# A routed two-layer network on one core: layouts made on the host, expert 0's weights split in quarters beside the shared layers, expert 2's weights loaded earlier

## The chip, the core and the metric

The kernel runs on one core of a Trainium2 chip. Its time is device microseconds from launch to end. It was timed before the change as the median of three runs.

## The reference

2048 tokens of 256 features pass a shared two-layer network whose last 64 output features come from one of 16 weight sets, chosen for each of the two batches. Then each token goes to the two best of 8 experts, and the result is added to the input.

```python
def cond(x, indices, fc1_w, fc1_b, fc2_w, fc2_b, experts_w, experts_b):      # x is 2 x 1024 x 256
    h = gelu(einsum('bnd,hd->bnh', x, fc1_w) + fc1_b)                        # 256 -> 1024, exact gelu
    shared = einsum('bnh,sh->bns', h, fc2_w) + fc2_b                         # 1024 -> 192
    expert_x = einsum('bnh,bph->bnp', h, experts_w[indices]) + experts_b[indices][:, None]   # 1024 -> 64
    return concatenate([shared, expert_x], axis=-1)

def ffn(xt, Wg, W1, b1, W2, b2):
    S = sigmoid(xt @ Wg)
    G, I = top_k(S, 2)
    h = gelu(einsum('nd,edf->enf', xt, W1) + b1[:, None])                    # tanh gelu, 256 -> 1024, 8 experts
    y = einsum('enf,efd->end', h, W2) + b2[:, None]                          # 1024 -> 256
    return einsum('ne,end->nd', combine(G, I), y)

out = x + ffn(cond(x, ...), ...)
```

## The kernel before

All engines run programs of their own that are written out by hand, with semaphores between them. To keep float32 accuracy, every operand of a large product is held as a high part (rounded, made by ScalarE) and a low part (the rest, made by VectorE as a subtraction); a product is three passes, high by high, high by low and low by high (`SPLITS`, L453).

The shared layers take the tokens in eight units of 256. In unit v, TensorE works through eight chunks of 128 hidden features: `stage1` (L463) makes chunk c of the first layer, six products; ScalarE applies gelu (L777) and writes the high part (L783), VectorE the low part (`lo_h`, L935). Second-layer products (`stage2`, L474) run one unit behind: in unit v the chunks of unit v - 1 alternate with `stage1`. In unit 0 there is no second layer yet, so its place is free. `between(c)` (L557) puts other work of TensorE between the chunks.

What the products need is turned on TensorE first. Weights lie row by row in memory, so fc1 (16 tiles), fc2 with the chosen weight set (24 tiles) and the biases are loaded into the buffers of the experts' raw weights (`wraw`), turned by products with the identity (`turn_setup`, L502; L521; L605), and split from PSUM by ScalarE (`setup_hi`, L808) and VectorE (`setup_lo`, L1028). Each x tile is turned in the unit ahead of its own, four products (`turn_x`, L483), and split by `hi_x` (L772) and `lo_x` (L930). The router's weights are folded through the second layer: `fold_router` (L529) and `fold_bias` (L537) on TensorE, then `fold_sum` (L1041 to L1044) and `fold_lo` (L1050) on VectorE with `logit_hi` (L822) on ScalarE between. Unit 1's first second-layer product waits for them.

After a unit, VectorE reads the logits (`cond_logits`, L943) and rows (`cond_rows`, L958), two units later chooses the two experts (`route_choose`, L970 to L977), and GpSimd scatters the rows into a table in memory, by expert (L415). Ahead of the scatters GpSimd splits the first expert's weights, in two passes (`split_first`, L399 and L404).

SyncE issues most loads in one order (L263 to L318). A load of an x tile waits until the tile before has been turned (`wait_past(sp, tr_done, v)`); expert weights follow in the order `load_raw(0, 0)`, the copy of x to the output, `b2bc`, `load_raw(1, 0)`, `load_raw(0, 1)`, `load_raw(1, 1)`. ScalarE's own queue brings itok, the biases and wg (L748 to L756).

When all units are routed, SyncE fills the tails of the expert regions (L324), loads expert units (L332), and in `during(e)` (L347) loads expert e + 2's weights ahead of the x rows of expert e's units. `load_raw` (L280) waits until the buffer is free and the load before has landed. TensorE runs a loop over units (L727) with one body for each number of tiles (L731 to L736), so its branches depend on the routing; ScalarE and VectorE split the next expert's weights between the chunks (L866, L1196, L1202).

## Time and profile before

| what | us |
|---|---|
| median of three runs | 405.25 (404.57 to 405.29) |
| the profiled execution | 407.69 |
| its span, first to last instruction | 406.0 |
| TensorE busy in it | 365.5 |
| ScalarE, VectorE, GpSimd busy | 244.2, 229.6, 119.8 |

The profile is one execution. PE stands for TensorE's products, PEld for its weight loads, DVE for VectorE, ACT for ScalarE, POOL for GpSimd, SP for SyncE; a q behind an engine is its sequencer. L463 is a line of the kernel before. The granted clock is that of TensorE, 1.00 for 2.4 GHz and 0.50 for 1.2 GHz.

### The profile page before, as it was taken

How to read it: one execution, taken by the hardware profiler on the slowest of the kernel's cores; microseconds unless marked ns; L12 is line 12 of the kernel's file. 1: busy time of each engine (PE TensorE's matmuls, PEld its weight loads, DVE VectorE, ACT ScalarE, POOL GpSimd, SP SyncE). 2: the span in 40 equal slices, each digit the busy share in tenths (PEclk: the TensorE clock that was granted, in tenths of full speed). 3: DMA queues.
4: the chain of work that ended last, by engine and by line, in shares of the span. 5: the costliest groups of instructions: out<-in, count | busy, mean ns of one | idle time of the engine just before them, and what ended most of it. 6: DMA issues, size and time to landing. Idle time of an engine off the chain costs nothing.

```text
span 406.0 us, 11466 instructions
## 1 busy us (share of the span) xinstructions
PE 365.5 (90%) x2995; PEld 359.0 (88%) x2996; DVE 229.6 (57%) x630; ACT 244.2 (60%) x524; POOL 119.8 (29%) x108
## 2 busy tenths in 40 slices
PE   6999989999987687399999699999999999999970
PEld 5999989999987687399999599999999999999960
DVE  3363775555656446356677755557655545567530
ACT  3555656656641067367779766678766666777520
POOL 2070642233334200043050443113433112305251
PEclk9689999999999899599999999999999999999995
DMA  7992315221112675942467773225832223303042
GB/s 225 322 358 60 116 38 163 63 80 54 55 41 88 195 212 158 337 79 53 138 148 222 158 193 64 38 41 143 209 66 53 41 38 66 66 0 39 3 50 26
DMA packets 33353, 45.66 MB, mean 112 GB/s; under 512 B 2762, under 2 KB 29714, under 8 KB 33170
## 3 DMA queue, kind: packets, MB, share of 16 engines
q1 hardware_dynamic: 25072, 35.28, 27.3%
q0 software_dynamic: 7584, 9.85, 15.2%
q10 hardware_dynamic: 674, 0.24, 0.5%
q8 instruction: 12, 0.20, 0.2%
q14 instruction: 11, 0.09, 0.1%
HBM read 31.87 MB, written 15.59 MB: 117 GB/s over the span
## 4 chain that ended last, share of the span: by engine, by line
PE 75%; DMA 6%; DVE 5%; issue 4%; ACT 2%; SPq 2%; ACTq 2%; POOL 1%; POOLq 0%; DVEq 0%
PE hps L637 24%; PE yps L645 22%; PE yps L474 11%; PE hps L463 11%; PE xps L483 4%; DMA raw<-in_L_ffn_W 3%; DMA wg_sb<-in_L_ffn_Wg 2%; ACT g L874 1%; DMA expert_rows<-fill 1%; PE rL L529 1%; POOL out_rows L446 1%; PE yps L502 1%; SPq L323 1%; SPq L324 0%; DVE same L972 0%
## 5 line engine op out<-in xcount | busy, mean ns | idle before, releaser
L935 DVE TENSOR_TENSOR hT<-g,hT 128x256 fp32r<-128x256 f32 (+1 forms) x200 | 91.9, 463 | 105.8 <-ACT hT L877 69.6
L637 PE MATMUL hps<-xT,w1s 128*128 (+1 forms) x816 | 135.2, 301 | 14.6 <-issue 7.3
L637 PEld LDWEIGHTS hps<-xT,w1s 128*128 128x128 f32 x816 | 115.7, 191 | 18.0 <-issue 16.0
L645 PE MATMUL yps<-w2s,hT 128*128 (+1 forms) x888 | 128.2, 283 | 0.5 <-DVE hT L935 0.5
L430 POOL DMA_INDIRECT out_rows<-ysb,yidx x39 | 65.0, 1666 | 188.5 <-DVE ysb L1155 181.2
L645 PEld LDWEIGHTS yps<-w2s,hT 128*128 128x128 f32 x888 | 116.6, 190 | 0.7 <-DVE hT L935 0.7
L874 ACT ACTIVATE g<-hps,biasT 128x256 f32<-128x256 f32 (+1 forms) x136 | 68.5, 503 | 54.0 <-PE hps L637 48.6
L877 ACT ACTIVATE hT<-g 128x256 fp32r<-128x256 f32 (+1 forms) x136 | 61.1, 449 | 4.3
L474 PE MATMUL yps<-fc2T,hT 128*128 (+1 forms) x384 | 57.1, 290 | 1.3 <-DVE rows L958 1.3
L463 PE MATMUL hps<-xT,fc1T 128*128 128x256 f32 x384 | 58.1, 292 | 0.1
L463 PEld LDWEIGHTS hps<-xT,fc1T 128*128 128x128 f32 x384 | 52.2, 199 | 0.4 <-ACT g L777 0.4
L474 PEld LDWEIGHTS yps<-fc2T,hT 128*128 128x128 f32 x384 | 50.4, 190 | 1.7 <-issue 1.7
L415 POOL DMA_INDIRECT expert_rows<-rows,idx x32 | 31.6, 988 | 51.6 <-DVE fillpos L1000 44.0
L783 ACT ACTIVATE hT<-g 128x256 fp32r<-128x256 f32 x64 | 26.6, 417 | 23.2 <-PE yps L474 23.2
L777 ACT ACTIVATE g<-hps,biasT 128x256 f32<-128x256 f32 x64 | 30.3, 473 | 13.3 <-PE hps L463 12.8
L1202 DVE TENSOR_TENSOR w2s<-raw,w2s (+1 forms) x28 | 19.4, 691 | 16.0 <-ACT w2s L866 14.9
L866 ACT ACTIVATE w2s<-raw x28 | 17.7, 631 | 10.6 <-issue 5.2
L1196 DVE TENSOR_TENSOR w1s<-raw,w1s 128x512 fp32r<-128x512 f32 x28 | 19.3, 691 | 6.5 <-ACT w1s L866 2.9
L483 PE MATMUL xps<-ident,xu 128*128 128x128 f32 x134 | 20.7, 292 | 0.1
L588 PE MATMUL yps<-ones 128*128 128x128 bf16 x136 | 16.5, 234 | 4.3 <-issue 3.1
L1186 DVE TENSOR_TENSOR xT<-xps,xT 128x384 f32 (+1 forms) x32 | 17.7, 554 | 0.1
L866 ACT ACTIVATE w1s<-raw 128x512 fp32r x28 | 17.5, 626 | 0.3 <-issue 0.2
(135 smaller groups left out, 249.5 us busy)
## 6 DMA issues: line engine op xcount, KB each, us to landing
raw<-in_L_ffn_W SPq DMA_DIRECT2D x16, 1024.0 KB, 5.0
xu<-expert_rows SPq DMA_DIRECT2D x17, 397.5 KB
expert_rows<-fill SPq DMA_DIRECT2D x8, 397.5 KB, 5.1
xu<-in_x SPq DMA_DIRECT2D x8, 256.0 KB
raw<-in_L_cond_fc_w SPq DMA_DIRECT2D x3, 512.0 KB, 7.0
b2bc<-in_L_ffn_b SPq DMA_DIRECT2D x1, 1024.0 KB, 11.7
out_rows<-ysb,yidx POOLq DMA_INDIRECT x39
raw<-in_L_cond_fc_w SPq DMA_DIRECT2D x2, 256.0 KB, 7.5
```

The costliest lines, as they stand in the source:

```text
L415: pool.indirect_dma_start(xs[:, :], bass.IndirectOffsetOnAxis(ap=idx[q][:, k, j:j + 1], axis=0), xrow[q][:, j, :], None).then_inc(scattere ...
L430: pool.indirect_dma_start(out[:, :], bass.IndirectOffsetOnAxis(ap=yidx[:, j:j + 1], axis=0), ysb[:, j, :], None, compute_op=ALU.add).then_ ...
L463: mm = nc.tensor.matmul(hps[:, c % 2, 0:n_rows], w[:, a, k, c * P:(c + 1) * P], cols(b, k), start=(n == 0), stop=(n == 3 * KD - 1))
L474: mm = nc.tensor.matmul(yps[:, j, 0:width], hT[:, a, c, j * P:(j + 1) * P], w(b, c), start=(c == 0 and n == 0), stop=(c == C - 1 and n == 2))
L483: mm = nc.tensor.transpose(xps[:, k, j * P:(j + 1) * P], xu[:, j, k * P:(k + 1) * P], ident[:, :])
L637: mm = nc.tensor.matmul(hps[:, c % 2, 0:n_rows], w1s[:, a, k, c * P:(c + 1) * P], xT[:, bass.ds(v % 2, 1), b, k, 0:n_rows], start=(n == 0) ...
L645: mm = nc.tensor.matmul(yps[:, j, 0:D], hT[:, a, c, j * P:(j + 1) * P], w2s[:, bass.ds(slot, 1), b, c, :], start=(c == 0 and n == 0), stop ...
L777: nc.scalar.activation(g[:, c, 0:n_rows], hps[:, c % 2, 0:n_rows], func, bias=bias).then_inc(gelu_done, 1)
L866: nc.scalar.activation(dst, src, ACT.Copy).then_inc(w_hi[m], 1)
L874: nc.scalar.activation(g[:, c, 0:n_rows], hps[:, c % 2, 0:n_rows], ACT.Gelu_apprx_tanh, bias=biasT[:, bass.ds(e * C + (C + c), 1)]).then_i ...
L877: nc.scalar.activation(hT[:, 0, c, 0:n_rows], g[:, c, 0:n_rows], ACT.Copy).then_inc(hhi_done, 1)
L935: nc.vector.tensor_tensor(hT[:, 1, c, 0:n_rows], g[:, c, 0:n_rows], hT[:, 0, c, 0:n_rows].bitcast(F32), ALU.subtract).then_inc(hsplit_done, 1)
```

## The change

The host hands over five more arrays: x, fc1, fc2 and the weight sets turned, and all biases as columns. The kernel loads them in the layout that the products want. The transposes of the shared part and their splits from PSUM are gone; the splits now read the loaded tiles. fc1 comes in four quarters, each split as it lands, and TensorE's unit 0 starts with the first quarter. Five bursts of ten products with ones, whose results nobody reads, stand beside the first chunks of unit 0, and the run of such products ahead of it grows from 24 to 56. fc2 is still loaded row by row as well, for the folding of the router.

GpSimd's split of expert 0's weights is gone: in units 2 to 5 ScalarE and VectorE split a quarter of each of the two matrices. Expert 2's weights are loaded beside x tiles 6 and 7, so `during(0)` loads none. The loops over units on ScalarE, VectorE and (for the scatters) GpSimd are written out.

```diff
 @block.sync
             def load_x(v):
-                wait_past(sp, tr_done, v)
-                sp.dma_start(xu[:, 0:J, 0:D],
-                             x_rows[bass.ds(v * UNIT, UNIT)].rearrange("(j p) d -> p j d", p=P)
-                             ).then_inc(x_landed, 16)
+                wait_past(sp, xlo_done, v)
+                sp.dma_start(xcols, x_turned[bass.ds(v, 1)].rearrange("a p j d -> p (a j) d")).then_inc(x_landed, 16)
...
+            load_fc1(0)
             load_x(0)
+            for g in range(1, C // 2):
+                load_fc1(g)
             sp.dma_start(fc2raw[:, 0, :], fc2_w[0:P, :]).then_inc(fc2_landed[0], 16)
             sp.wait_ge(tok_landed, 16)
...
+            load_fold(0)
+            load_x(1)
+            sp.dma_start(fc2t[:, :, :], fc2_turned[:, :, :]).then_inc(fc2t_landed, 16)
+            load_exp(0)
+            for b in range(B):
+                sp.dma_start(cbx[SHARED - P:P, b:b + 1], exp_b[bass.ds(which[b], 1), :].rearrange("a q -> q a")
+                             ).then_inc(cbx_landed, 16)
+            load_fold(1)
+            load_exp(1)
...
-            sp.wait_ge(set_tr, 2 * KD)
+            sp.wait_ge(set_lo, C // 2)
             load_raw(0, 0)
+            load_x(2)
+            sp.wait_ge(fold_mm, 7)
+            load_raw(0, 1)
+            load_x(3)
             sp.dma_start(out[0:N], x_rows).then_inc(out_set, 16)
...
             sp.dma_start(b2bc[:, :, :], b2.partition_broadcast(P)).then_inc(b2_landed, 16)
+            load_x(4)
+            sp.wait_ge(set_lo, C // 2 + 6)
             load_raw(1, 0)
+            load_x(5)
+            load_raw(1, 1)
+            for v in range(6, NV):
+                load_x(v)
+                load_raw(2, v - 6)
...
             def during(e):
-                for m in range(2):
-                    load_raw(e + 2, m)
+                if not isinstance(e, int):
+                    for m in range(2):
+                        load_raw(e + 2, m)
                 with sp.Fori(lo + 2, hi + 2) as i:
                     load_unit(i)
-            with sp.Fori(0, E - 2) as e:
+            during(0)
+            with sp.Fori(1, E - 2) as e:
                 during(e)
 @block.gpsimd
-            split_first(0)
-            split_first(1)
 @block.tensor
+                if isinstance(v, int) and v == 0 and c % 2 == 0:
+                    pe.wait_ge(set_lo, c // 2 + 1)
...
                 def between(c):
+                    if not back and c < 5:
+                        idle_products(10, 1)
                     if route and c == 5:
                         route_places(v - 2)
+                    if not back and 5 <= c < 7:
+                        fold_router(c - 5, 0)
+                        fold_router(c - 5, 1)
+                    if not back and c == 7:
+                        fold_bias()
                     if c == LAG and not route and back:
+                        pe.wait_ge(set_lo, C // 2 + 4)
                         pe.wait_ge(fold_ready, 1)
+                    if not route and back and 5 <= c < 7:
+                        fold_router(2, c - 5)
...
-                    if c == 3 and not last:
-                        turn_x(v + 1)
...
-            keep_clock(3)
+            keep_clock(7)
 @block.scalar
-            act.dma_start(brow[0:C, :], fc1_b.rearrange("(c p) -> c p", p=P)).then_inc(small_landed, 16)
-            act.dma_start(brow[C:C + E * C, :], b1.rearrange("e (c p) -> (e c) p", p=P)).then_inc(small_landed, 16)
-            for k in range(KD):
-                act.dma_start(wg_sb[:, k, :], wg[k * P:(k + 1) * P, :]).then_inc(small_landed, 16)
+            act.dma_start(biasT[:, :], bias_turned[:, :]).then_inc(small_landed, 16)
+            act.dma_start(wg_sb[:, :, :], wg.rearrange("(k p) e -> p k e", p=P)).then_inc(small_landed, 16)
...
+            fc1_hi(0)
+            hi_x(0, 0)
+            fc1_hi(1)
+            act.wait_ge(small_landed, 32)
...
+                    if isinstance(v, int) and v == 0:
+                        if c in (1, 3):
+                            fc1_hi(2 + c // 2)
+                        if c == 7:
+                            fc2_hi(0)
+                            fc2_hi(1)
+                    if isinstance(v, int) and v == 1 and c == 1:
+                        logit_hi(0)
...
+                    if 2 <= v < NV - 2 and c in (0, 5):
+                        split_first_hi(c // 5, v - 2)
 @block.vector
+            def fc2_lo(n):
...
+                    nc.vector.tensor_scalar(fc2_part(0, n), fc2_raw(n), 1.0, 0.0, ALU.mult, ALU.add).then_inc(set2_hi, 1)
+                    dve.wait_ge(set2_hi, n - 1)
+                nc.vector.tensor_tensor(fc2_part(1, n), fc2_raw(n), fc2_part(0, n).bitcast(F32), ALU.subtract
+                                        ).then_inc(set_lo, 1)
+            def spread_bias():
+                dve.wait_ge(small_landed, 32)
+                dve.wait_ge(cbx_landed, 16 * B)
...
+                nc.vector.tensor_copy(cbT[half:P, :, 1, :], cbx[half:P, :].unsqueeze(2).broadcast_to([P - half, B, P])
+                                      ).then_inc(bias_ready, 1)
...
+                    if isinstance(v, int) and v == 0:
+                        if c in (0, 3):
+                            fc1_lo(2 + c // 3)
+                        if c in (5, 6):
+                            fc2_lo(c - 3)
+                        if c == 6:
+                            spread_bias()
+                        if c == 7:
+                            fc2_lo(0)
+                            fc2_lo(1)
+                            fold_sum(0)
+                    if isinstance(v, int) and v == 1:
+                        if c == 0:
+                            fold_lo(0)
+                        if c in (2, 5):
+                            fc2_lo(4 + c // 5)
+                        if c == 7:
+                            fold_sum(1)
...
+                    if 2 <= v < NV - 2 and c in (0, 7):
+                        split_first_lo(c // 7, v - 2)
 def kernel(**inputs):
+    laid_out("x_turned", np.asarray(inputs["x"]).reshape(-1, UNIT, d // P, P).transpose(0, 3, 2, 1))
+    laid_out("fc1_turned", np.asarray(fc1).reshape(hid, d // P, P).transpose(2, 1, 0))
+    laid_out("fc2_turned", np.asarray(fc2).reshape(shared, hid // P, P).transpose(2, 1, 0))
+    laid_out("exp_turned", np.asarray(part).reshape(part.shape[0], part.shape[1], hid // P, P).transpose(0, 3, 2, 1))
...
```

## Rows read from the trace of the kernel before

**Rows 1.** The page, parts 1 and 4: busy us, and the chain's shares

```profile
PE 365.5 (90%) x2995; PEld 359.0 (88%) x2996; DVE 229.6 (57%) x630; ACT 244.2 (60%) x524; POOL 119.8 (29%) x108
PE 75%; DMA 6%; DVE 5%; issue 4%; ACT 2%; SPq 2%; ACTq 2%; POOL 1%; POOLq 0%; DVEq 0%
```

**Rows 2.** The chain in order of time, the start: start us, us, what

```profile
3.10 7.85 DMA wg_sb<-in_L_ffn_Wg
25.75 0.91 PE rL L537 x8
27.87 1.65 PE hps L463 x6
29.52 1.17 PE yps L474 x6
31.39 0.44 PE yps L502 x4
35.58 0.79 PE rL L529 x8
43.13 1.42 PE hps L463 x12
```

**Rows 3.** Windows, the start: length, busy us by engine, clock, DMA share, GB/s

```profile
0.00:3.40 3.40, 2.23 (x22) 2.27 (x24) 0.53 (x3) 1.50 (x3) 2.54 (x18) 1.00 0.35 116
3.40:9.90 6.50, 3.94 (x25) 3.33 (x23) 2.67 (x14) 2.01 (x4) 0.21 (x1) 1.00 0.97 285
9.90:16.70 6.80, 5.82 (x29) 5.71 (x28) 1.71 (x3) 2.78 (x8) 0.00 (x0) 0.50 1.03 265
```

**Rows 4.** Windows: unit 2, a later unit, the last unit with both layers

```profile
41.67:55.58 13.91, 12.48 (x107) 12.26 (x107) 11.91 (x31) 7.69 (x19) 7.90 (x8) 1.00 0.21 65
92.64:104.76 12.12, 12.12 (x108) 12.08 (x107) 7.09 (x30) 7.63 (x18) 4.03 (x4) 1.00 0.13 47
104.76:116.42 11.66, 11.66 (x103) 11.62 (x103) 6.55 (x29) 7.25 (x17) 4.02 (x4) 1.00 0.14 47
```

**Rows 5.** Timeline: start us, us, instruction, idle time before and its releaser

```profile
46.95 5.19 POOL L404 TENSOR_TENSOR w2s<-raw,w2s 128x512 fp32r<-128x512 f32 x4
47.04 1.37 DVE L971 TENSOR_TENSOR same<-z 128x128 f32<-128x128 f32 x1
52.22 0.18 PE L489 MATMUL rL<-chosen,ones 128*128 128x8 bf16 x1 [1.43 <-DVE chosen L977]
...
119.67 0.28 DVE L971 TENSOR_TENSOR same<-z 128x128 f32<-128x128 f32 x1
```

**Rows 6.** Costs: groups by line, timeline (L588, L1155), waits of DVE

```profile
L935 DVE TENSOR_TENSOR hT<-g,hT 128x256 fp32r<-128x256 f32 (+1 forms) x200 | 91.9, 463 | 105.8 <-ACT hT L877 69.6
L1196 DVE TENSOR_TENSOR w1s<-raw,w1s 128x512 fp32r<-128x512 f32 x28 | 19.3, 691 | 6.5 <-ACT w1s L866 2.9
...
146.00 0.62 PE L588 MATMUL yps<-ones 128*128 128x128 bf16 x8
...
172.72 0.35 DVE L1155 TENSOR_SCALAR ysb<-rows,meta 128x256 f32<-128x256 f32 x1
...
DVE z L943 <- PE yps L474: 7.4, 6, 1.5
```

**Rows 7.** Expert 0 to 1: chain, timelines of SP, ACT, PE, branches (ns min/median/max)

```profile
158.21 7.85 DMA raw<-in_L_ffn_W
...
162.87 0.39 SPq L292 DMA_DIRECT2D raw<-in_L_ffn_W  x1
...
166.31 0.63 ACT L866 ACTIVATE w2s<-raw  x1 [4.81 <-DMA raw<-in_L_ffn_W]
169.39 1.65 PE L637 MATMUL hps<-xT,w1s 128*128 x6 [6.83 <-issue]
...
L731 PEldq COMPARE_BRANCH  x22: 68/168/1704, 147.9 to 341.8; - x22
L733 PEldq COMPARE_BRANCH  x2: 169/2813/5457, 162.8 to 231.0; - x2
```

More of the change, by code:

```diff
@@ L33, with adaln_ffn @@
 LOGIT_MAX, LOGIT_MIN = 16.64, -88.73
-def adaln_ffn(nc, x, itok, fc1_w, fc1_b, fc2_w, fc2_b, exp_w, exp_b, wg, w1, b1, w2, b2, out):
+def adaln_ffn(nc, x, itok, fc1_w, fc1_b, fc2_w, fc2_b, exp_w, exp_b, wg, w1, b1, w2, b2,
+              x_turned, fc1_turned, fc2_turned, exp_turned, bias_turned, out):
     B, L, D = x.shape
@@ L275, in _ @@
+            load_fold(0)
[7 more added lines that the diff above has]
+            load_exp(1)
+            for b in range(B):
                 sp.dma_start(cbias[:, b, SHARED:D],
[L276 removed]
+                             exp_b[bass.ds(which[b], 1), :].rearrange("a q -> (a q)").partition_broadcast(P)
@@ L416, in scatter @@
                                                 xrow[q][:, j, :], None).then_inc(scattered[q], 16)
-            with pool.Fori(0, NV, 2) as v:
+            for v in range(0, NV, 2):
                 for q in range(2):
@@ L847, in _ @@
             cond_unit(1, 1, route=False)
-            with act.Fori(2, NV - 2, 2) as v:
-                for q in range(2):
-                    cond_unit(v + q, q)
+            cond_unit(2, 0)
+            cond_unit(3, 1)
+            for v in range(4, NV - 2):
+                cond_unit(v, v % 2)
             cond_unit(NV - 2, 0)
@@ L1081, in _ @@
             cond_unit(3, 1)
-            with dve.Fori(4, NV - 2, 2) as v:
-                for q in range(2):
-                    cond_unit(v + q, q)
+            for v in range(4, NV - 2):
+                cond_unit(v, v % 2)
             cond_unit(NV - 2, 0)
```

311 lines of the change are left out of this document (135 added, 176 removed).

## The prediction

> **What bounds the kernel now.** I read the page first. TensorE is busy 90% of the span and the chain that ended last is 75% PE [rows 1], so a gain must come from PE work that leaves the program or from stretches in which PE stands or runs slowly. The chain in order of time shows these, and the reader is to see three.
>
> The first is the start. Nothing of the shared part runs before the wg transfer lands at 10.95 (3.10 + 7.85), since the bias is built behind it. The first second-layer product of unit 1 starts only at 29.52, after set-up transposes and router products on PE [rows 2]. From 9.90 to 16.70 the granted clock is 0.50 (1.2 GHz), after a stretch in which PE was busy 3.94 of 6.50 us [rows 3].
>
> The second is unit 2. It takes 13.91 us, a later unit 12.12, and the last one, without the turning of a next x tile, 11.66 [rows 4]. The reason for 13.91 stands in the timeline: while GpSimd subtracts expert 0's weights (46.95 for 5.19), the DVE comparison at L971 takes 1.37 us; alone it takes 0.28. PE waits 1.43 for the routing choice behind it [rows 5].
>
> The third is the start of the experts. PE stands 6.83 us before 169.39, and ACT has waited 4.81 for expert 2's second weights, which landed at 166.06 (158.21 + 7.85) [rows 7].
>
> **Part A, the start up to unit 1's first second-layer product (29.52 before).** Gone are all transposes of fc1, fc2, biases and x tile 0; the layouts come by DMA. In their place PE runs five bursts of ten idle products. What is late next is the data and DVE.
>
> PE: unit 0's chunk 2 needs the first gelu, which waits for biasT and wg. They are now the second and third transfers of ACT's queue instead of up to the fifth, so they land at 10.95 at the latest; I take 10.5, and the gelu adds 0.5. From 11.0 follow six chunks of 0.71 (1.42 for two [rows 2]), three bursts of ten at 0.62/8 each [rows 6], four router halves at 0.79 and the bias products at 0.91 [rows 2]: 11.0 + 4.3 + 2.3 + 3.2 + 0.9 = 21.7.
>
> Data: the second layer needs fc2_turned and expert part 0. In queue order 3.41 MB have to move for the first and 3.67 MB for both, and about 0.24 MB of small transfers go beside them. Load_x(1) now waits for the split of x tile 0 with all these queued behind it on SP; that split needs only the first 0.5 MB, and the rest in front of it keeps the queue full. By the windows before, 116 GB/s for 3.4 us and 285 for 6.5 give 2.25 MB by 9.90, and 265 from there [rows 3]: 15.2 and 16.2, and with 0.8 for the landing (my estimate) 16.0 and 17.0. The 4-byte loads of expert biases follow and have no row: between nothing and 2.
>
> DVE from 16.0: two parts, each a copy (512 columns, 0.70 as twice the 0.35 for 256) and a subtraction of 0.69, one lo_h of 0.46 between, three bias copies at up to 0.35 [rows 6]: 16.0 + 2.8 + 0.5 + 1.0 = 20.3. So the bias products start when PE arrives anyway, and end at 21.7. DVE then still has a lo_h and two subtractions until 22.1. From here to the product before, the fold took 1.2 (26.66, where L537 ends, to 27.87 [rows 2]): 23.3. PE fills the gap with chunks 0 and 1. It still waits a little, and before such a wait cost clock (1.65 and 1.17 for six instead of about 0.71 [rows 2]), 1.4 in all; I take half: 24.0. **A gains 5.5.** Bounds: data at 14 and full clock, 21.5, gains 8; data and small loads 2 later and chunks at half clock (1.3 instead of 0.7), 27.5, gains 2.
>
> **Part B, the rest of unit 1.** Two fc2 groups and one x tile, four transposes each, go from PE at 0.44 [rows 2]: **1.3**. Its two router halves stay.
>
> **Part C, units 2 to 7.** Five turnings of x go: 12.12 - 11.66 = 0.46 each [rows 4], 2.3. GpSimd's split is gone, so DVE keeps its 0.28, and unit 2 falls from 13.91 to 12.12: 1.8. Together **4.1**. What takes GpSimd's place: in units 2 to 5 ACT makes two high parts of 0.63 and DVE two low parts of 0.69 per unit [rows 6, 7]. ACT goes from 7.63 to 8.9 busy and DVE from 7.09 to 8.5, of 11.7 [rows 4]. I price both at nothing, since DVE waits 7.4/6 = 1.2 us per unit for PE before the logits [rows 6]; if the cover is gone, 1.4 per unit, 5.5 for four. C lies between -1.4 and 4.6.
>
> The loads that move: every load_x now waits for the low part of the tile before instead of its transposes, so it is issued about two chunks later, still some 9 us ahead of its use; DMA moves one 0.26 MB tile in about a microsecond even at 265 GB/s. Behind raw(0,1) (1 MB, 4 us) tile 3 still has about two. Expert 2's loads stand behind load_x(6) and load_x(7) and wait for splits of unit 5; queued behind the first is tile 7, not needed before unit 6. Nothing.
>
> **Part D, the start of the experts.** Expert 2's loads leave the place behind the tail fills, so ACT's 4.81 goes. But PE stood for a reason of its own too: its branch at L733 took 5.46 us from 162.8, which ends at 168.3, later than ACT's release; the second time the same branch took 0.17, and the longest at L731 1.70 [rows 7]. The Trainium skill (Runtime: NRT & Kernel Launch, Instruction fetch mechanics) says that a taken branch to a page that is not loaded has to fetch it by DMA before it goes on. The trace agrees as far as first and second time go; by that rule alone the branch stays a stall and D is near nothing, by the wait of ACT alone D is 4.8.
>
> From the rows: the branch stood while expert 2's second and then expert 3's first weights, 1 MB each, were under way (issued at 158.21 and 162.87 [rows 7]). After the change expert 3's two loads come at about 161, since nothing of expert 2 holds them, and have just begun when the branch comes. I put its stall between 1.70 and 5.46, nearer the shorter row since the transfers have only begun, at 3.0: **D gains 2.5**. Bounds: nothing, and 3.8 plus 2.0 where PE also keeps its clock (1.65 for six instead of 0.71, and the next two groups alike) 5.8.
>
> **Sum.** 5.5 + 1.3 + 4.1 + 2.5 = 13.4. The profiled execution took 407.69 with a span of 406.0; it lies 2.4 above the median of the runs. Taken off the profiled one that is 394.3, off the median of 405.25 it is 391.8.
>
> **Rivals.**
> - The branch at L733 is cheap once expert 2's loads are gone: D is 5.8, 388.5. For it: 1.70 at L731. Against: expert 3's loads move up into the same place. 0.17.
> - A wait replaces the transposes: the start is bound by fc2_turned, the expert part and the 4-byte bias loads, and A gains 2: 395.3. For it: more bytes stand in front of the second layer than before, and the DMA share was 0.97 already [rows 3]. 0.15.
> - The splits in units 2 to 5 land on the path, C is -1.4: 397.3. For it: ACT and DVE work strictly in order. Against: 1.2 us of wait per unit. 0.06.
> - Slower: the unrolled units of ACT and DVE, the new PE loop entry and its turns meet weights, the output copy and b2bc that now load from about 32 to 46, and each first-taken stretch of code stalls as L733 did. At 5.46 each it decides from the third, as 13.4 / 5.46 is 2.5: 391.8 + 3 x 5.46 = 408.2. For it: the one stall of 5.46 under load. Against: before, straight code of units 0 and 1 ran through a saturated queue without such a stall. 0.06.
> - The forecast, 391.8: 0.56. By half of the bounds it reaches from 387.5 to 396. That moving expert 2's loads does nothing lies in it: D is nothing, 394.3.
>
> **Range and chances.** From 385 to 399: it holds the forecast and the first three rivals, and leaves out the slower one and the far ends. About 0.2% is what a measurement of this kernel can tell from no change. Faster by more 0.93, within 0.01 (two stalls of the last rival come near it), slower 0.06.
>
> **What would show it.** A right: no transposes ahead of the first stage, its chunk 2 at 11, the first second-layer product near 24, and DVE, not PE, ending last before it. C right: six units of 11.7, and L971 at 0.28 in all. D right: no wait of ACT for expert 2's weights and a long branch between expert 0 and 1 of about 3 us. Wrong: the first gelu after 12, a landing of fc2_turned after 18, PE waiting for ACT or DVE in units 2 to 5, or PE standing 5 us again before expert 1's fourth chunk.

## The result, and the profile after

The changed kernel takes 399.62 us (median of four runs, 398.53 to 400.87), the kernel before 405.27: a ratio of 0.9859, 95% interval 0.9818 to 0.9901. It is 5.65 us faster, where 13.4 were forecast, and lies above the range of 385 to 399. The profiled execution took 400.87 with a span of 399.2, against 406.0 before, so the two traces account for 6.8 us:

| part | from, to (us after) | before | after | gain | forecast |
|---|---|---|---|---|---|
| A, up to unit 1's first second-layer product | 0, 30.55 | 29.52 | 30.55 | -1.0 | 5.5 |
| B, rest of unit 1 | 30.55, 41.23 | 12.15 | 10.68 | 1.5 | 1.3 |
| C, units 2 to 7 | 41.23, 112.84 | 74.75 | 71.61 | 3.1 | 4.1 |
| D, from there to the end | 112.84, 399.2 | 289.58 | 286.36 | 3.2 | 2.5 |

Nearly the whole miss is part A. The page of the changed kernel, part 1 and the chain's shares, against [rows 1]:

```profile
PE 365.7 (92%) x3000; PEld 359.9 (90%) x3001; DVE 230.7 (58%) x645; ACT 245.0 (61%) x526; POOL 105.2 (26%) x92
...
PE 78%; issue 5%; DVE 4%; ACT 4%; DMA 3%; ACTq 2%; SPq 1%; POOL 1%; POOLq 0%; DVEq 0%
```

TensorE is as busy as before although its transposes are gone: idle products and slow products took their place. The chain in order of time at the start, against [rows 2]:

```profile
7.04 11.21 DMA raw<-in_L_cond_experts_w
...
18.29 1.95 PE rL L516 x16
20.24 1.14 PE hps L476 x6
21.38 3.21 PE rL L516 x16
24.59 1.48 PE hps L476 x6
26.07 1.72 PE rL L524 x8
27.79 2.76 PE hps L476 x12
30.55 0.96 PE yps L487 x6
```

The wait for wg is gone, but the router's fold now waits for the expert's rows until 18.25, and from 20.5 to 30.8 the granted clock is 0.50 (1.2 GHz). A second chain ends beside it, in VectorE's timeline:

```profile
22.59 0.43 DVE L1011 TENSOR_SCALAR fc2T<-raw 128x512 fp32r<-128x512 f32 x1 [0.96 <-DMA raw<-in_fc_turned]
...
25.57 0.29 DVE L1025 COPY ysb<-cbx 64x256 f32<-64x256 f32 x1
```

fc2_turned lands at 22.6, and the biases that the last products of the fold need are ready at 25.85, as late as TensorE, which starts the bias products at 26.07. The windows, the same stretches as [rows 3], then the fold, unit 2, a later unit, and two stretches of the experts' start (length, busy us of TensorE, its weight loads, VectorE, ScalarE and GpSimd, granted clock, DMA share, GB/s):

```profile
0.00:3.40 3.40, 2.23 (x22) 2.27 (x24) 0.54 (x3) 1.50 (x3) 2.55 (x18) 1.00 0.24 63
3.40:9.90 6.50, 6.50 (x69) 6.21 (x67) 2.57 (x14) 2.25 (x4) 0.20 (x1) 1.00 0.95 229
9.90:16.70 6.80, 5.32 (x56) 4.69 (x54) 2.73 (x6) 3.16 (x8) 0.00 (x0) 1.00 1.06 225
20.50:30.55 10.05, 10.05 (x48) 9.86 (x47) 6.92 (x19) 4.04 (x11) 0.00 (x0) 0.50 0.78 197
41.23:53.99 12.76, 12.05 (x103) 11.80 (x103) 8.52 (x35) 8.56 (x22) 0.00 (x0) 1.00 1.02 376
100.00:111.76 11.76, 11.76 (x104) 11.71 (x103) 6.55 (x28) 7.24 (x18) 4.09 (x4) 1.00 0.13 48
135.00:150.00 15.00, 11.76 (x114) 11.17 (x115) 4.50 (x8) 5.20 (x11) 0.00 (x0) 0.77 0.64 191
150.00:165.00 15.00, 12.21 (x79) 11.39 (x77) 9.68 (x20) 11.68 (x25) 0.00 (x0) 0.85 0.32 107
```

From 3.4 to 9.9 us 229 GB/s were moved where it was 285 before, at the same busy share of the DMA engines (0.95 and 0.97), and 225 instead of 265 after that. Later units take 11.76 as forecast (11.7), unit 2 takes 12.76. The chain in unit 2 shows why:

```profile
44.13 0.23 DVE fold L1038
...
44.55 0.37 ACT w1s L797
44.92 0.15 issue
45.07 0.46 ACT g L745
45.53 0.04 issue
45.58 0.97 PE hps L476 x6
```

ScalarE makes the last part of the router's weights late, then a high part of expert 0, and only then the gelu for which TensorE waits. GpSimd's slowing is gone, as the comparison [rows 5] shows in its line now, and the branches that answer to L733 and L731 [rows 7] are L701 and L699 (duration in ns, shortest, median, longest, then first and last start):

```profile
L948 DVE TENSOR_TENSOR same<-z x8: 277/282/285, 46.8 to 122.3; 128x128 f32<-128x128 f32 x8
```

```profile
L701 PEldq COMPARE_BRANCH  x2: 169/228/288, 162.0 to 225.0; - x2
```

```profile
L699 PEldq COMPARE_BRANCH  x22: 68/166/2846, 145.6 to 335.1; - x22
```

The branch between expert 0 and 1 fell from 5.46 us to 0.29, the other one rose from 1.70 to 2.85 us.

### The profile page after: what moved, and what is told of

It reads as the page before. It is cut to its first block, busy times and chain, and to the rows that moved or that the text cites. A ratio compares the mean times of both kernels' runs of the same rounds, so it can differ in the third digit from the quotient of the medians.

```text
span 399.2 us, 11339 instructions
## 1 busy us (share of the span) xinstructions
PE 365.7 (92%) x3000; PEld 359.9 (90%) x3001; DVE 230.7 (58%) x645; ACT 245.0 (61%) x526; POOL 105.2 (26%) x92
## 4 chain that ended last, share of the span: by engine, by line
PE 78%; issue 5%; DVE 4%; ACT 4%; DMA 3%; ACTq 2%; SPq 1%; POOL 1%; POOLq 0%; DVEq 0%
PE hps L605 25%; PE yps L613 23%; PE yps L487 12%; PE hps L476 11%; PE xps L496 3%; DMA raw<-in_L_cond_experts_w 3%; ACT g L848 3%; PE rL L516 2%; POOL out_rows L457 1%; SPq L269 1%; PE yps L545 1%; PE hps L545 1%; ACT hT L851 0%; ACTq L840 0%; DVE rows L935 0%
## 5 line engine op out<-in xcount | busy, mean ns | idle before, releaser
L912 DVE TENSOR_TENSOR hT<-g,hT 128x256 fp32r<-128x256 f32 (+1 forms) x200 | 89.7, 449 | 99.1 <-ACT hT L851 70.1
L605 PE MATMUL hps<-xT,w1s 128*128 (+1 forms) x816 | 137.1, 304 | 8.7 <-ACT g L848 5.4
L605 PEld LDWEIGHTS hps<-xT,w1s 128*128 128x128 f32 x816 | 117.5, 191 | 11.3 <-issue 10.6
L426 POOL DMA_INDIRECT expert_rows<-rows,idx x32 | 32.4, 1013 | 95.8 <-DVE fillpos L977 88.2
L487 PE MATMUL yps<-fc2T,hT 128*128 (+1 forms) x384 | 56.0, 287 | 1.0 <-DVE rows L935 1.0
L545 PE MATMUL yps<-ones 128*128 128x128 bf16 x202 | 24.1, 239 | 4.2 <-issue 3.1
L1223 DVE TENSOR_TENSOR w2s<-raw,w2s (+1 forms) x28 | 19.4, 693 | 11.8 <-ACT w2s L840 10.5
L545 PEld LDWEIGHTS yps<-ones 128*128 128x128 bf16 x202 | 16.1, 108 | 4.5 <-issue 4.0
L545 PE MATMUL hps<-ones 128*128 128x128 bf16 x128 | 18.6, 250 | 0.0
## 6 DMA issues: line engine op xcount, KB each, us to landing
raw<-in_fc_turned SPq DMA_DIRECT2D x1, 768.0 KB, 13.9
```

Of the source, the lines that this page charges most:

```text
L426: pool.indirect_dma_start(xs[:, :], bass.IndirectOffsetOnAxis(ap=idx[q][:, k, j:j + 1], axis=0), xrow[q][:, j, :], None).then_inc(scattere ...
L487: mm = nc.tensor.matmul(yps[:, j, 0:width], hT[:, a, c, j * P:(j + 1) * P], w(b, c), start=(c == 0 and n == 0), stop=(c == C - 1 and n == 2))
L545: nc.tensor.matmul(at, ones[:, :], ones[:, :], start=True, stop=True)
L605: mm = nc.tensor.matmul(hps[:, c % 2, 0:n_rows], w1s[:, a, k, c * P:(c + 1) * P], xT[:, bass.ds(v % 2, 1), b, k, 0:n_rows], start=(n == 0) ...
L912: nc.vector.tensor_tensor(hT[:, 1, c, 0:n_rows], g[:, c, 0:n_rows], hT[:, 0, c, 0:n_rows].bitcast(F32), ALU.subtract).then_inc(hsplit_done, 1)
```

## Experiments

All times of a stage are from the profile; ratios are to the kernel before on the same chip, whose median was 406.7 to 407.6 us in these comparisons instead of 405.27, so medians are compared through the ratio. "Landing" is the time from issue to landing of fc2_turned, "product" the start of unit 1's first second-layer product, "experts" the stretch from the last addition at L920 (L943 before) to the end of the span, "branch" the longest time at the branch that answers to L733. The kernel before has no fc2_turned ("-"). Each stage is read from one profile.

| kernel | ratio (95%) | landing | product | unit 2 | experts | branch |
|---|---|---|---|---|---|---|
| before | 1 | - | 29.52 | 13.91 | 280.7 | 5.46 |
| changed | 0.9859 (0.9818 to 0.9901) | 13.9 | 30.55 | 12.76 | 277.5 | 0.29 |
| a0_again | 0.9824 (0.9759 to 0.9888) | 13.1 | 31.91 | 12.75 | 275.4 | 0.29 |
| e1_bcast_late | 0.9777 (0.9701 to 0.9852) | 8.3 | 25.58 | 12.77 | 279.1 | 0.37 |
| e2_hold | 0.9831 (0.9758 to 0.9904) | 11.4 | 29.14 | 12.75 | 279.4 | 0.37 |
| e3_turned_first | 0.9992 (0.9951 to 1.0033) | 10.0 | 35.58 | 12.75 | 274.8 | 0.38 |
| e4_warm | 0.9939 (0.9895 to 0.9983) | 14.2 | 30.70 | 12.75 | 280.3 | 0.38 |
| e10_bcast_same | 0.9829 (0.9769 to 0.9889) | 12.7 | 30.79 | 12.77 | 276.1 | 0.29 |
| e11_rows_early | 0.9733 (0.9670 to 0.9797) | 7.9 | 24.92 | 12.77 | 278.1 | 0.37 |
| e12_bcast_twice | 0.9841 (0.9796 to 0.9886) | 13.0 | 32.38 | 12.77 | 276.3 | 0.37 |
| e5_raw2_back | 0.9912 (0.9880 to 0.9944) | 12.0 | 28.85 | 12.75 | 282.0 | 1.97 |
| e6_before_raw2 | 1.0009 (0.9971 to 1.0047) | - | 27.14 | 13.91 | 283.5 | 7.20 |
| e7_pool_split | 0.9820 (0.9727 to 0.9913) | 12.9 | 31.75 | 13.93 | 276.7 | 0.38 |
| e8_split_c1 | 0.9858 (0.9778 to 0.9938) | 13.7 | 31.06 | 12.25 | 275.9 | 0.30 |
| e9_no_idle | 1.0072 (1.0038 to 1.0107) | 11.6 | 29.27 | 12.76 | 286.6 | 7.24 |
| e13_idle_moved | 0.9771 (0.9724 to 0.9818) | 13.1 | 29.42 | 12.77 | 277.8 | 0.38 |
| e14_unrolled | 1.0028 (0.9995 to 1.0062) | 11.9 | 29.18 | 12.77 | 282.0 | 6.10 |
| b1_late_c1 | 0.9702 (0.9658 to 0.9745) | 10.1 | 26.32 | 12.24 | 276.0 | 0.30 |
| b2_late_c1_idle8 | 0.9853 (0.9808 to 0.9898) | 9.2 | 24.52 | 12.25 | 282.3 | 6.84 |
| b3_late_c1_idle6 | 0.9722 (0.9681 to 0.9763) | 8.4 | 26.14 | 12.23 | 279.0 | 0.28 |

**What delays the start.** Four kernels first.

```diff
e1_bcast_late: ScalarE's two early broadcasts, issued last by SyncE
-            for b in range(B):
-                act.dma_start(cbias[:, b, 0:SHARED], fc2_b.partition_broadcast(P)).then_inc(bias_landed, 16)
...
             load_exp(1)
             for b in range(B):
+                sp.dma_start(cbias[:, b, 0:SHARED], fc2_b.partition_broadcast(P)).then_inc(bias_landed, 16)
+            for b in range(B):
e2_hold: behind the cbx loads, ahead of load_fold(1)
+            sp.wait_ge(fc2t_landed, 16)
+            sp.wait_ge(expt_landed[0], 16)
e3_turned_first: the load of fc2t, load_exp(0) and the cbx loads go ahead of
                 fc2raw[:, 0], load_fold(0) and load_x(1)
e4_warm: idle products in unit 0 ahead of the two halves of each fold and of fold_bias
+                        idle_products(40 if c == 5 else 16, 1)
                         fold_router(c - 5, 0)
+                        idle_products(16, 1)
                         fold_router(c - 5, 1)
                     if not back and c == 7:
+                        idle_products(24, 1)
                         fold_bias()
```

> The changed kernel with the broadcasts of fc2_b (cbias, the two small transfers that ScalarE issues in the first 3.1 us) moved behind SyncE's other set-up loads. In the changed kernel fc2_turned lands at 22.6 us and unit 1's first second-layer product starts at 30.55. Theory 'packets' (the many 768-byte packets of the broadcasts, which run while the first quarters of expert 0's weights are under way, slow everything behind them on SyncE's queue): ScalarE's waits for the quarters (2.40 and 2.18 us) shrink to under 1 us in sum, fc2_turned lands at about 20.6, unit 1's product starts at about 28.6, total about 397.7. Theory 'bytes' (only the sum of bytes ahead counts): fc2_turned stays within 0.5 us of 22.6, the product within 0.5 of 30.55, total 399 to 400. Theory 'clock' (TensorE's half clock over the router products is the bound): the product moves only as far as the expert rows' landing (18.25) does.

> The changed kernel with SyncE waiting for fc2_turned and the first half of the turned expert part to land before it issues what is wanted later (rows of fc2 for the second fold, the second expert half, the later copies). Theory 'interleaving' (transfers issued behind fc2_turned take turns with it on the same DMA engines): fc2_turned lands at 18.5 to 19.5 instead of 22.6, VectorE's part for the first second-layer product is ready 3 to 4 us earlier, the product starts at 27 to 29 (TensorE's fold at half clock then decides), total 396 to 398.5. Theory 'bytes': fc2_turned lands at 22 to 22.6, the later rows 2 us or more after where they were, the product at 30.5 to 32, total 400 to 402. Theory 'clock': fc2_turned may land early, but the product stays at 30 or later, since TensorE's fold ends at 26.1 whatever lands.

> The changed kernel with fc2_turned, the turned expert part and the copies for the router issued ahead of x of unit 1 and of the rows of fc2. Theory 'bytes' and theory 'interleaving' alike: fc2_turned lands at about 14 to 16, as the forecast had it for the changed kernel (16.0), but the rows that TensorE folds land at about 22, so TensorE's fold begins 3 to 4 us later and ends at about 29 to 30: the product starts at 31 to 33, total 400 to 403. Theory 'only fc2_turned's landing decides' (the forecast's step, t = landing + 8): the product at 22.5 to 24, total 392 to 394.

> The changed kernel with idle products also beside unit 0's last three chunks, where TensorE folds the router's rows in products of eight columns at a granted clock of 0.50. Theory 'clock': at full clock the fold's 16 products halve from 3.21 us, the fold ends at 23 to 24 instead of 26.07 and unit 1's first second-layer product starts at about 28.7 instead of 30.55, total about 397.8. Theory 'data' (fc2_turned at 22.6 and the VectorE work behind it, ready at 25.85, tie with the fold): the product starts at 30.0 to 30.6, a gain of under 0.5 us, though the clock is 1.00; total 399 to 400.

e1 did more than expected: fc2_turned, issued at 8.23, lands 8.3 later, at 16.5, which is the forecast's 16.0 nearly, and the product starts at 25.58, 5 us earlier than in the changed kernel. ScalarE's two waits for the quarters fall from 4.58 us together to 1.05. e4 refutes the clock as the sole cause: from 16.40 on the granted clock is 1.00 where it was 0.65, and the product starts at 30.70. The windows of the changed kernel and of e4:

```profile
16.40:30.55 14.15, 12.46 (x67) 12.07 (x66) 7.15 (x19) 5.60 (x14) 0.00 (x0) 0.65 0.86 207
```

```profile
16.40:30.70 14.30, 13.91 (x176) 13.47 (x174) 7.15 (x19) 5.91 (x15) 0.00 (x0) 1.00 0.87 209
```

e2 is inconclusive: its landing is 2.5 us shorter, but its product, 29.14, lies among those of the other kernels with early broadcasts (28.85 to 32.38). e3 brings fc2_turned forward and the rows back: TensorE's fold starts at 21.56, as expected, and the product at 35.58, 2.6 us later than the latest forecast for it, at half clock throughout. "Only fc2_turned's landing decides" falls.

Then what it is about the broadcasts. One kernel keeps them early but on SyncE's queue. Two load a buffer that nothing reads, from ScalarE's queue at the old early place, with the real broadcasts late: one loads 128 different rows of 768 bytes of fc2_turned, the other the one row of fc2_b 128 times, each twice.

```diff
e10_bcast_same: behind load_fc1(0) and load_x(0)
+            for b in range(B):
+                sp.dma_start(cbias[:, b, 0:SHARED], fc2_b.partition_broadcast(P)).then_inc(bias_landed, 16)
             for g in range(1, C // 2):
e11_rows_early: e1, and on ScalarE's queue
+            for b in range(B):
+                act.dma_start(junk[:, b, :], fc2_turned[:, b, :]).then_inc(junk_landed, 16)
e12_bcast_twice: e1, and on ScalarE's queue
+            for b in range(B):
+                act.dma_start(junk[:, b, :], fc2_b.partition_broadcast(P)).then_inc(junk_landed, 16)
```

> The changed kernel with the two broadcasts of fc2_b kept early, but issued by SyncE on the same queue as the weights, behind x of unit 0 and ahead of the second quarter of expert 0's weights of the first layer. It tells what it is about the broadcasts that delays fc2_turned by 6 us. Theory 'turns' (packets of 768 and of 1024 bytes take turns when they come from two queues, and the first then take 124 to 185 ns each; from one queue they cost 55 ns): fc2_turned lands at 17.5 to 19, about 1.2 us of issuing and 0.9 of transfer behind the 16.5 of the kernel with late broadcasts, and unit 1's first second-layer product starts at 26.5 to 28. Theory 'broadcast' (one row of 768 bytes read 256 times is slow by itself): fc2_turned lands after 21, the product after 29.5.

> The changed kernel with late broadcasts of fc2_b, and in their old early place on ScalarE's queue two loads of the same size and the same packets (128 of 768 bytes each) into a buffer that nothing reads, from 128 different rows. Theory 'one row' (reading one row 256 times is what slows the weights beside it): fc2_turned lands at 16.5 to 18.5 as with late broadcasts, unit 1's first second-layer product starts at 25.3 to 27. Theory 'small packets' (256 packets of 768 bytes from a second queue are enough): fc2_turned lands after 20.5, the product starts at 28.5 to 32.

> The same, but the two early loads are broadcasts of fc2_b's row into the buffer that nothing reads, while the broadcasts that the kernel uses stay late: the early traffic of the changed kernel, and the late traffic of the other. Theory 'one row' and theory 'small packets' both: unit 1's first second-layer product at 28.6 to 32, as in all the runs with early broadcasts. If it starts before 27, the delay is not from the early broadcasts but from something else that moving them changed (ScalarE's or SyncE's issuing).

e10 refutes "turns", e11 against e12 shows "one row": the same number, size and place of packets, and 24.92 against 32.38 us. The DMA queues from 4 to 10 us (packets, MB, packet time as a share of 16 engines; q1 has the weights, q10 ScalarE's transfers), of the changed kernel, e1, e11 and e12:

```profile
q1 hardware_dynamic: 934, 1.12, 57.9%
q10 hardware_dynamic: 533, 0.20, 35.6%
...
raw<-in_fc_turned SPq DMA_DIRECT2D x1, 768.0 KB, 13.9
```

```profile
q1 hardware_dynamic: 1205, 1.74, 100.1%
q10 hardware_dynamic: 281, 0.01, 2.7%
...
raw<-in_fc_turned SPq DMA_DIRECT2D x1, 768.0 KB, 8.3
```

```profile
q1 hardware_dynamic: 1174, 1.64, 85.2%
q10 hardware_dynamic: 567, 0.21, 13.2%
...
raw<-in_fc_turned SPq DMA_DIRECT2D x1, 768.0 KB, 7.9
```

```profile
q1 hardware_dynamic: 833, 0.96, 51.9%
q10 hardware_dynamic: 551, 0.20, 44.0%
...
raw<-in_fc_turned SPq DMA_DIRECT2D x1, 768.0 KB, 13.0
```

Taking e1's 281 small packets off, one packet of 768 bytes took (44.0 - 2.7)% x 16 x 6 us / 270 = 147 ns in e12 and (13.2 - 2.7)% x 96 / 286 = 35 ns in e11. In the same six us the weights' queue moved 0.96 and 1.64 MB. The time of these packets is not what delays the weights, though. e8 (described below) has the changed kernel's early broadcasts, and from 4 to 10 us:

```profile
q1 hardware_dynamic: 917, 1.10, 59.8%
q10 hardware_dynamic: 554, 0.20, 12.6%
```

That is (12.6 - 2.7)% x 96 / 273 = 35 ns a packet, as in e11, and yet q1 moved as little as in the changed kernel, fc2_turned landed 13.7 us after its issue and the product started at 31.06. Over the eleven kernels with the early broadcasts on ScalarE's queue and the loads in the changed kernel's order, q1 moved 0.96 to 1.17 MB in these six us, whatever the packets took.

The six us are not the whole delay either: the 0.68 MB between e11 and e12 are 2.5 us at e11's rate (an estimate), and fc2_turned landed 6.1 us later. The rest comes after the broadcasts have ended, at 10.4 us: the packets of fc2_turned run from 12.6 to 21.7 us in e12 and from 11.8 to 15.5 in e11. Why reading one row is slow, and how the delay grows behind it, stays open.

**What the start of the experts gains.**

```diff
e5_raw2_back: expert 2's loads where they were, in the changed kernel
             for v in range(6, NV):
                 load_x(v)
-                load_raw(2, v - 6)
...
-                if not isinstance(e, int):
-                    for m in range(2):
-                        load_raw(e + 2, m)
+                for m in range(2):
+                    load_raw(e + 2, m)
e6_before_raw2: the kernel before, with this part of the change alone
```

> The changed kernel with expert 2's weights loaded where the kernel before loads them, at the start of the experts. Theory 'weights' (the wait for expert 2's halves was on the path, and its removal is the gain of the start of the experts): ScalarE waits again about 4.8 us for the landing and TensorE about 6.8, as before; the first 384-wide product comes about 3.2 us later after the first expert product (34.1 instead of 30.6 us), total about 402.8 where the unaltered changed kernel has 399.6. Theory 'clock and branches' (the stage's time is set by the granted clock and by the stalls at branches, and the load was hidden): the wait returns but the distance stays within 1.5 us of 30.6, and the total within 1 us.

> The kernel before with one part of the change alone: expert 2's weights are loaded in the shared part (beside x tiles 6 and 7) instead of at the start of the experts. Theory 'weights': ScalarE's wait of 4.81 us for them goes, TensorE's branch between expert 0 and 1 (5457 ns in the kernel before) takes under 0.5 us as in the changed kernel, and the stretch from the first expert product to the first 384-wide one is 30 to 31 us instead of 34.1: the total is 2.5 to 4 us less than the kernel before. Theory 'code' (the branch stalls because its target is reached for the first time, whatever is loaded beside it): 2 to 5.5 us of the branch stay, the total is within 1.5 us of the kernel before.

e5's total is as "weights" had it (the ratio 0.9912 against 0.9824 unaltered, the intervals just touching), but not for its reason: ScalarE waits 0.6 us, not 4.8, and the branch takes 1.97. In e6 ScalarE's wait is gone, and nothing is gained, since the branch takes 7.20. So in the kernel before the wait was not the path; the branch was. In the changed kernel the place of these loads does matter: e5 takes 403.99 us, the unaltered kernel beside it 400.85.

**Idle products, and where the code lies.** e9 was to show what the idle products are worth at the start. It lost 9 us at the other end of the kernel, so three kernels followed: e13 moves the products and keeps their number, e14 runs nearly the same products with thirty of them written out instead of looped, b2 (below) has thirty more.

```diff
e9_no_idle
-                    if not back and c < 5:
-                        idle_products(10, 1)
e13_idle_moved
-                    if not back and c < 5:
+                    if not back and c >= 3:
                         idle_products(10, 1)
e14_unrolled
-            keep_clock(7)
+            keep_clock(3)
+            idle_products(30)
```

> The changed kernel without the five bursts of ten idle products beside unit 0's chunks. Theory 'landing decides': the granted clock may fall to 0.50 in unit 0, its chunks then take about 1.4 us each instead of 0.76, but TensorE waits for the expert rows (18.3 us) and the part of the second layer (22.6) anyway; unit 1's first second-layer product stays at 30 to 31.7 us, the total within 1 us of the changed kernel. Theory 'clock': the slow chunks push the router's fold back and the product comes 2 to 4 us later, 33 to 35.

> The changed kernel with the five bursts of ten idle products beside unit 0's chunks 3 to 7 instead of 0 to 4, so TensorE's program has the same instructions in number. Theory 'code position' (which branch stalls depends on where the code lies): the branch between expert 0 and 1 takes under 0.6 us and the one after the first tiles 2.4 to 4.1 us, as in the changed kernel, and the experts' stage, from the last second-layer addition to the end, is 275 to 280 us; the total is 398 to 401. Theory 'timing' (the stall of 7.2 us without idle products came from the clock or the start's timing): a stall of 5 to 7 us returns and the stage takes 282 to 287, total over 404.

> The changed kernel with the loop of idle products ahead of unit 0 run three times instead of seven, and thirty idle products written out behind it: nearly the same work (54 products instead of 56), but the code behind is moved by thirty products. Theory 'code position': the branch between expert 0 and 1 stalls for 5 to 7.5 us as with thirty more products beside the chunks (6.84), the experts' stage, from the last second-layer addition to the end, takes 281 to 287 us instead of 275 to 278, and the total is 403 to 408. Theory 'timing': nothing changes, the branch takes under 0.6 us, the total is 398 to 401.

At the start the five bursts are worth nothing while fc2_turned is late: 29.27 without them. No run leaves them out with late broadcasts. What was lost behind shows at the branch, in e9 (L699 there), e13 (L701), e14 (L702), b2 (L703), and, of the kernel before with expert 2's loads moved, e6 (L737):

```profile
L699 PEldq COMPARE_BRANCH  x2: 169/3703/7237, 163.5 to 233.3; - x2
```

```profile
L701 PEldq COMPARE_BRANCH  x2: 169/276/382, 161.3 to 224.1; - x2
```

```profile
L702 PEldq COMPARE_BRANCH  x2: 169/3133/6097, 160.1 to 229.2; - x2
```

```profile
L703 PEldq COMPARE_BRANCH  x2: 169/3503/6837, 153.3 to 223.2; - x2
```

```profile
L737 PEldq COMPARE_BRANCH  x2: 169/3683/7197, 160.7 to 231.1; - x2
```

e14's chain there is one gap, and TensorE runs slowly behind it (1.65 us for six products instead of 0.71):

```profile
160.44 0.48 ACT g L849
160.92 6.41 issue
167.33 1.65 PE hps L606 x6
```

e14 computes the same, with two idle products fewer, and takes as long as the kernel before (1.0028, 0.9995 to 1.0062): the position of the code alone is worth as much as the whole change. e4, with 112 more idle products ahead, has no stall, so it is not the number that counts.

Code comes on DMA queues q8 and q14; q8 is the one that goes with this branch. In e14 the branch stands from 160.05 to 166.15 us. The queues from 160.05 to 163.60 and from 163.60 to 164.70, then the changed kernel, whose branch starts at 162.04, from 158.5 to 159.5 (q1 has the weights, in e14 those of expert 3):

```profile
q1 hardware_dynamic: 487, 1.22, 86.5%
```

```profile
q1 hardware_dynamic: 391, 0.40, 102.7%
q8 instruction: 1, 0.02, 5.6%
```

```profile
q8 instruction: 1, 0.02, 5.5%
```

In e14 the code starts to move 3.6 us into the branch, at 163.64, lands at 164.63, and the branch ends 1.5 us later. All twenty traces agree. In the five kernels with a branch of 5.46 to 7.24 us the transfer starts 2.9 to 4.7 us into the branch, in e5 0.6 us ahead of it, and in all six the branch ends 1.4 to 1.6 us after the transfer. In the fourteen with a short branch the transfer has landed at least 2.0 us before the branch starts. So the branch waits for this transfer.

That the transfer starts late because of the weights on q1 is argued, not shown. For it: with the same TensorE code, expert 2's weights beside the branch made it longer (0.29 in the changed kernel, 1.97 in e5). Against a simple rule: in e6, also with the same TensorE code as its base, moving these weights away made it longer too (5.46 to 7.20).

The Trainium skill (Runtime: NRT & Kernel Launch, Instruction fetch mechanics) says that code is fetched in blocks of 256 instructions and that a taken branch to a block that is not at hand waits for its fetch. The trace agrees: the branch ends behind such a transfer, one packet of 16 KB, and thirty products, 60 instructions (a weight load and a product each), decide whether it has to wait.

**The splits of the first experts, in units 2 to 5.**

```diff
e7_pool_split: GpSimd's split_first is back, and
-                    if 2 <= v < NV - 2 and c in (0, 5):
-                        split_first_hi(c // 5, v - 2)
...
-                    if 2 <= v < NV - 2 and c in (0, 7):
-                        split_first_lo(c // 7, v - 2)
e8_split_c1
-                    if 2 <= v < NV - 2 and c in (0, 5):
+                    if 2 <= v < NV - 2 and c in (3, 6):
...
-                    if 2 <= v < NV - 2 and c in (0, 7):
+                    if 2 <= v < NV - 2 and c in (3, 7):
```

> The changed kernel with experts 0 and 1 split by GpSimd again, and the splits of ScalarE and VectorE in units 2 to 5 taken out. Theory 'shared port or memory' (GpSimd's splits slow VectorE's additions beside them, 1.37 us against 0.28 in the kernel before, and this is the shared part's gain): units 2 to 5 take 12.1 us each while GpSimd splits, the stall of 0.71 us in unit 2 goes, so the six units from 2 to 7 take 0.5 to 1.5 us more than the 71.6 of the changed kernel. Theory 'splits cost on ScalarE' (the splits in the order of ScalarE are the cost, and GpSimd's are free): unit 2 falls to 11.8 and the others stay at 11.76: 1 us less in the sum, total about 398.6.

> The changed kernel with the splits of expert 0 and 1 beside chunks 3, 6 and 7 of a unit instead of chunks 0, 5 and 7. Theory 'order on ScalarE' (unit 2's 0.71 us stall is the split that stands ahead of the unit's first gelu while the router's last part is late): unit 2 takes 11.8 to 12.1 us instead of 12.76, units 3 to 5 stay at 11.76, the sum from unit 1's last products to unit 7's is 0.7 to 1.0 us less, total about 398.8. Theory 'moved' (the split costs ScalarE the same 0.37 us wherever it stands and ScalarE is near its limit): a stall of about the same size shows beside chunk 3 or 6 in each of units 2 to 5, the sum is the same or up to 1 us more.

With GpSimd's split unit 2 takes 13.93, the 13.91 of [rows 4], and the units after it 11.75 to 11.85, the same as with the splits on ScalarE and VectorE: those cost nothing there, and GpSimd's split cost 1.7 us (13.93 against e8's 12.25) in one unit. In e8 the 0.37 us of ScalarE leave the path, a gain of 0.51. By their ratios neither total can be told from the changed kernel's.

a0_again is the changed kernel unaltered.

> The changed kernel unaltered, run again beside the others, to show what comes back in a second profile and what does not. If the start is a matter of the order of transfers, unit 1's first second-layer product is again at 30.0 to 31.0 us and unit 2 again takes 12.6 to 12.9 us, the later units 11.7 to 11.8. If the start's delay were a disturbance of the one profile, the product is at 24 to 27. The experts' stage (from the first product of unit 7's last twelve to the end; 286.4 in the first profile) may differ by up to 3 us either way with the granted clock between 135 and 165 us (0.77 and 0.85 there in the first profile), if the clock is what varies.

The start's delay and unit 2 came back, and the experts' stage was 2.1 us shorter. Over the 14 profiles whose branch took under 0.4 us it is between 274.8 and 280.3; over the five with a branch of 5.46 to 7.24, between 280.7 and 286.6, so the two groups almost touch. The granted clock there differs from run to run: 0.77 and 0.85 in the changed kernel's windows above, and in e3, the shortest:

```profile
135.00:150.00 15.00, 9.68 (x143) 9.10 (x141) 5.42 (x21) 2.16 (x4) 1.98 (x2) 1.00 0.64 182
150.00:165.00 15.00, 10.92 (x87) 9.89 (x86) 9.58 (x19) 11.75 (x27) 0.00 (x0) 1.00 0.56 125
```

**Versions meant to beat both.** b1 is e1 and e8 together; b2 has ten idle products beside all eight chunks of unit 0 on top of it, b3 six.

> The changed kernel with the late broadcasts of fc2_b and with the splits beside chunks 3, 6 and 7 of units 2 to 5: a version meant to beat both kernels. If the two gains are independent, unit 1's first second-layer product starts at 25.3 to 26, unit 2 takes 12.25 instead of 12.76, and the total is 4.5 to 6 us less than the changed kernel, by the stage times. If the experts' start gives part of it back (other transfers and a lower granted clock there), 2 to 4 us.

> The version with late broadcasts and shifted splits, with ten idle products beside all eight chunks of unit 0 instead of the first five. Theory 'clock' (with the data early, TensorE's half clock over the router's fold is now on the path): the granted clock is 1.00 up to 26 us, the fold, the bias products and the last twelve products save about 2.8 us and the three more bursts cost 1.7, so unit 1's first second-layer product starts at 24.0 to 25.3 and the total is about 1 us less. Theory 'data': it starts at 25.6 to 26.5 as without. On the experts' stage: if the 30 more instructions move the code so that the branch between expert 0 and 1 stalls, that stage takes 5 to 10 us more, and the total is over 400.

> The version with late broadcasts and shifted splits, with six idle products beside each of unit 0's eight chunks, 48 instead of 50 in all, so that the code behind is moved by two products only. Theory 'code position': the branch between expert 0 and 1 takes under 0.6 us, the experts' stage 275 to 279 us; with the start at 24.0 to 25.5 us the total is 393 to 395. Theory 'timing': the early start itself brings the stall (6.84 us with eighty products), and the total is 398 to 402. If six products beside a chunk are too few to hold the clock, unit 1's first second-layer product starts at 25.5 to 26.5.

b1 has the lowest ratio, 0.9702 at 394.88 us; b3's and e11's intervals overlap it. All three lie below both kernels, b1 also below the unaltered repeat a0_again by its interval. b2 has the better start, 24.52 at a granted clock of 1.00, loses it to the branch and cannot be told from the changed kernel. b3 has no stall, but its granted clock from 16 to 26 us is 0.57 and its start is b1's.

## Why the prediction was wrong

**A, the step that failed: the landing of fc2_turned, 16.0 forecast and 22.6 measured.** The rates were wrong: 116, 285 and 265 GB/s were taken over from the windows before, and the "0.24 MB of small transfers" beside the weights were priced by their bytes. Most of these are the two broadcasts of fc2_b. In the changed order they cost 6 us of landing and 5 of the product, as e1 shows. The rates taken over had them in, since they ran before too; why they cost more in the changed order is not shown. The same delay made the router's fold wait for the expert's rows until 18.25, a wait that the sum did not have and that is gone in e1. The 0.8 for the landing, which had no row, was near: the last packet of fc2_turned ends at 21.71, VectorE starts on it at 22.59. With late broadcasts fc2_turned lands at 16.5 in e1, and in e1, e11, b1 and b3 the product starts at 24.92 to 26.32, against 24.0. Of the rest, the half clock was put at 0.7, half of 1.4; b2, at full clock, gains 1.1 and 1.8 over e1 and b1 even with three more bursts. biasT and wg landed at about 5 and 6 us, not 10.5; that gained little, since ScalarE then waited for the quarters of the first weights ahead of its gelus (2.40 and 2.18 us). The rival with A at 2, bound by fc2_turned, named the right mechanism, but A lost 1.0.

**B** was right: 1.5 for 1.3.

**C** was right for each later unit (11.76 against 11.7), for GpSimd's slowing (1.7 against 1.8) and for the splits, priced at nothing in units 3 to 5. The missing 1.0 is unit 2 alone: 0.5 of it is the split placed ahead of the first gelu (e8); the rest, about 0.5, is the wait for the router's last part, made by VectorE and ScalarE in that unit, which was not priced. It still stands in e8's chain.

**D** came out at 3.2 for 2.5 by luck. The branch L733 was put at 3.0 for the weights under way; it took 0.29, while L731's rose by 1.14. The step that failed is that the stall was tied to the weights alone. Whether it comes is set by where the code lies (e9, e13, e14, b2), which nothing in the change aimed at; how long it lasts hangs on the weights too (e5), in a way that is not settled (e6). In the kernel before, e6 shows, moving expert 2's loads gains nothing by itself. The rival with a cheap branch was therefore right about the branch, and the slower rival about the kind of thing that happens: in e14 one stall of 6.1 and the slow products behind it take the gain away. The unaltered kernel's experts' stage also differed by 2.1 us between its two profiles, so 3.2 is not far from that.

**The range's inner part** was mis-added: half of the bounds of A, C and D gives 388.7 to 397.6, not 387.5 to 396. The result lies outside either.

## What to carry to other kernels

Price a transfer by what it does to its neighbours, not by its bytes or by its own packets' time: here the broadcast of one row to all partitions belonged behind the weights on which the start depends. When an edit far away changes the time of a later stage, look at the first time of each branch on the bound engine: a loop written out or thirty idle products more cost 6 us elsewhere here, so an idle product is to be counted as code too. Judge a change by stages of the trace, since a stage that got better can be hidden by such a stall in another one.

## What was not expected of the hardware

- Two early loads of 128 packets of 768 bytes, all from one row, cut what the weights' queue moved beside them in six us from 1.64 MB (as many packets from different rows, e11) to 0.96 (e12). Their own packets' time does not tell: 147 ns in e12, 35 ns in e8 with 1.10 MB.
- The same TensorE program with thirty products moved from a loop into straight code took 6.10 us instead of 0.29 at one branch the first time, and 169 ns the second time. The branch ended 1.5 us after a transfer of code that had started 3.6 us into it.
- The router's fold, sixteen products of eight columns, took 3.21 us at a granted clock of 0.50 although TensorE was busy through the whole stretch from 20.50 to 30.55, and idle products ahead of each half kept it at 1.00 (e4).
